# Pumping the next chunk's work at every second head of a linear-attention scan

## The edit

`pump()` is called in front of heads 0, 2, 4, ... 14 only, instead of in front of all 16. The three calls behind the loop stay as they are, as does the loop that empties the generator after the stage.

```diff
             slot_dv = [P.snap("dv")] * 2
             for hh in range(H):
-                pump()
+                if hh % 2 == 0:
+                    pump()
                 sl = hh % 2
                 base = sl * 1024
```

## The program it belongs to

```python
x = x + _layernorm(attn(_layernorm(x), ...))
x = x + _layernorm(ffn(_layernorm(x), ...))

# attn: 16 heads of 64, features of width 64, causal
q, k, v = split(x @ w_qkv.T + b_qkv)
qf, kf  = features(q), features(k)   # normalize, project, square * exp
kv_cum  = cumsum(kf * v) ; k_cum = cumsum(kf)
out     = (qf . kv_cum) / max(qf . k_cum, 1e-6)
out @ w_out.T + b_out

# ffn: rails of width 16, up to 16,384 hidden, gelu, then w_cproj
```

## The kernel as it stood

| what | before |
|---|---|
| measured time, median of 2 | 4405.25 us (4389.73 to 4420.77) |
| the profiled execution's own time | 4366.5 us |
| its span, slowest core | 4365.0 us |
| spans of the 8 cores | 4328.2 to 4365.0 us |
| mean granted TensorE clock | 0.718 |
| busy PE, DVE, ACT | 2266.8, 1064.0, 775.5 us |

### Its profile

How to read it: one execution, slowest core, us unless ns; L and a number is a source line. 1 busy time by engine, 2 the same in 40 slices (tenths; PEclk the granted TensorE clock), 3 DMA queues, 4 the chain that set the end, 5 groups by cost and what they waited for, 6 DMA issues and landing times.

```text
span 4365.0 us, 30386 instructions; the slowest of 8 cores (4328.2 to 4365.0 us)
## 1 busy us (share of the span) xinstructions
PE 2266.8 (52%) x10368; PEld 1011.2 (23%) x10368; DVE 1064.0 (24%) x1774; ACT 775.5 (18%) x1065; POOL 51.4 (1%) x73
## 2 busy tenths in 40 slices
PE   0334434444434354444444666666665566666665
PEld 0212212222222222222222222222222222222222
DVE  0333333333333333333335100000003200000003
ACT  0211112221121212122110311111111211111111
POOL 1000000000000000000000000000000000000000
PEclk9666666666665666666655778888887678788887
DMA  8000000000000000000001122222223022222221
GB/s 163 5 10 5 5 10 1 0 0 1 1 0 0 1 1 0 0 1 0 1 0 24 22 39 39 39 39 39 39 39 68 10 39 39 39 39 39 39 39 39
DMA packets 55076, 99.55 MB, mean 23 GB/s; under 512 B 2368, under 2 KB 18880, under 8 KB 53824
## 3 DMA queue, kind: packets, MB, share of 16 engines
q0 software_dynamic: 44880, 80.82, 11.4%
q1 hardware_dynamic: 10048, 16.79, 1.2%
HBM read 170.03 MB, written 8.39 MB: 41 GB/s over the span
## 4 chain that ended last, share of the span: by engine, by line
PE 47%; DVE 23%; DMA 11%; ACT 10%; issue 7%; DVEq 2%; ACTq 0%; POOL 0%; SPq 0%; POOLq 0%
PE psB L802 24%; DMA wc<-wcT 8%; PE psA L396 5%; PE psA L765 4%; DVE oacc L820 3%; PE psA L429 3%; DVE qk_bf L406 2%; PE psB L600 2%; DVE railsM L527 2%; DMA xa_bf<-x_carry 2%; PE psA L272 1%; DVE f32s L319 1%; DVE pn_bf L346 1%; DVEq L83 1%; PE psA L339 1%
## 5 line engine op out<-in xcount | busy, mean ns | idle before, releaser
L802 PE MATMUL psB<-hsl,wc 128*128 128x512 bf16 x4096 | 1062.7, 406 | 539.8 <-DMA wc<-wcT 419.5
L802 PEld LDWEIGHTS psB<-hsl,wc 128*128 128x128 bf16 x4096 | 376.7, 102 | 1088.1 <-issue 764.6
L776 ACT ACTIVATE hsl<-psA 128x512 bf16<-128x512 f32 x512 | 306.2, 598 | 1348.0 <-PE psA L765 1345.7
L820 DVE TENSOR_TENSOR oacc<-oacc,psB 128x2048 f32<-128x2048 f32 x56 | 128.1, 2288 | 1433.1 <-PE psB L802 1433.1
L396 PE MATMUL psA<-ln_bf,wqkv_bf 128*128 128x256 bf16 x1536 | 243.5, 335 | 85.1 <-DVEq L83 85.1
L266 PE MATMUL psA<-xa_bf,allones_bf 128*128 128x256 bf16 x256 | 59.1, 409 | 376.8 <-DMA xa_bf<-x_carry 214.6
L765 PE MATMUL psA<-ln,railsM 32*128 32x512 bf16 x512 | 211.8, 416 | 22.8 <-DVEq L83 13.5
L396 PEld LDWEIGHTS psA<-ln_bf,wqkv_bf 128*128 128x128 bf16 x1536 | 180.6, 120 | 143.0 <-issue 91.1
L578 ACT ACTIVATE f32sB<-f32sB 64x256 f32<-64x256 f32 x128 | 53.2, 416 | 822.1 <-DVEq L83 822.1
L429 PE MATMUL psA<-wqkv_bf,ln_bf 128*128 128x512 bf16 x512 | 173.9, 514 | 34.1 <-DVEq L83 34.1
L339 PE MATMUL psA<-qk_bf,omega_bf 64*64 64x256 bf16 x384 | 50.9, 414 | 211.5 <-DVEq L83 211.5
(11 more groups left out here) (150 smaller groups left out, 2023.6 us busy)
## 6 DMA issues: line engine op xcount, KB each, us to landing
wc<-wcT POOLq DMA_DIRECT2D x32, 2048.0 KB, 18.1
x_sb<-x_own SPq DMA_DIRECT2D x8, 1024.0 KB, 23.7
y_out<-oacc SPq DMA_DIRECT2D x8, 1024.0 KB, 4.5
wqkv_bf<-wqkvT POOLq DMA_DIRECT2D x8, 768.0 KB, 49.8
xa_bf<-x_carry POOLq DMA_DIRECT2D x8, 512.0 KB, 5.9
wout_bf<-woutT POOLq DMA_DIRECT2D x8, 256.0 KB, 68.1
rut_bf<-rut POOLq DMA_DIRECT2D x4, 128.0 KB, 5.6
omega_bf<-omega POOLq DMA_DIRECT2D x2, 128.0 KB, 15.9
```

The source lines that it names most:

```text
L776: A_((lambda a, fcl=fcl, zsl=zsl, hb=hb: a.activation(hb[:, fcl * 512:(fcl + 1) * 512], psA[:, zsl * 512:(zsl + 1) * 512], AF.Gelu)), wait ...
L802: t.matmul(psB[:, ob * 512:(ob + 1) * 512], wcbufs[fcl // 8][:, (fcl % 8) * 1024 + obi * 128: (fcl % 8) * 1024 + (obi + 1) * 128], hb[:, f ...
L820: V_((lambda v, g=g, obg=obg: v.tensor_tensor(AP(oacc, obg * 4096 + g * 512, [[8 * 1024, 128], [1024, 4], [1, 512]]), AP(oacc, obg * 4096 ...
```

## Measured

The edit saved 0.51% of the run time.

| what | before | after |
|---|---|---|
| time, median (runs) | 4375.77 us (28) | 4348.61 us (29) |
| ratio after to before | | 0.9949, interval 0.9928 to 0.9971 |
| span, slowest core of the profile | 4365.0 us | 4318.9 us |
| mean granted clock, that core | 0.718 | 0.707 |

The change makes the kernel 0.5% faster: 22 us by the ratio (4375.77 x 0.0051), 13 to 32 us by its interval. The medians lie 27 us apart; they take in all executions, while the ratio leaves out those in a slower state, in which the cores of one die or of both show a lower clock. Here are lines of the page after: the busy totals, and two groups of part 5 (busy, mean ns of one | idle before, releaser).

What follows compares the result with a forecast made beforehand. Where the change acts no engine is full: each head is one chain over DVE, PE and ACT. Gains of 2.0 and 2.3 us a chunk over 7 chunks give 30 us, cut to 27 for the clock: 4378 us, range 4340 to 4412.

Steps and rivals of the forecast that it cites:

- A V pass between heads costs 5.2 us.: Among the heads, a V pass costs DVE a 3.96 us wait plus 1.22 us of eviction, together 5.2 us.
- The pass ahead of the projection costs 3.2 us there.: Before the output projection, the pass fills 3.21 us of PE idling, eviction hidden: 3.2 instead of 5.2, gain 2.0 us.
- The pass behind the projection leaves 2.9 us.: Behind the output projection, 4.73 us of DVE evictions cover the pass, leaving 2.9 instead of 5.2 us, gain 2.3.
- The transposes cost the same in either place.: Moved from the heads to behind the layer norm, they bring DVE the same 1.23 us copy.
- The spread-out passes run at the low clock for longer, 1 to 3 us a chunk.: Among the heads, bare heads between QKV passes may prolong the low clock, costing an estimated 1 to 3 us a chunk.
- the sum of 4.3 us: Predicted gain per chunk from both V-pass slots, 2.0 and 2.3 us, in 7 of 8 main chunks: 30 us.
- The strongest way to the other side: Spread-out passes lose the fast clock wholly, by 4 to 6 us a chunk; gain eaten, time 4410 us.

## Afterwards

### Why the prediction was right, and which of its terms were off

The prediction was 4378 us against 4405 before, 27 us less. Measured, the kernel is 0.5% faster than the one before (ratio 0.9949, 0.9928 to 0.9971), and the time, 4348.61 us, lies in the range of 4340 to 4412. The 4378 itself is 29 us too high, nearly all of it because the time before, 4405.25 us, came from two executions; over 28 it is 4375.77 us.

**The main cause is that the two V projection passes of the next chunk moved from between the heads to behind the loop, ahead of the output projection and behind it, where PE stood idle, and that the matmuls now stand in one dense run at the full clock.** (A V pass is 18 matmuls and one DVE copy of the result out of PSUM, its eviction. A bare head is one with no segment of the next chunk in front of it. A slot is one of the three pump calls behind the loop, which before found nothing left to emit.) In the mean the two passes cost 4.7 and 4.0 us between the heads, and cost 0.9 and 1.5 us in the slots. Pumping at heads 0 to 7, which fills the same slots but spreads nothing, took 193.67 us a chunk; the changed kernel takes 194.17 and the kernel before 198.57. Spreading the segments and leaving the slots behind the loop empty took 199.99. How much is overlap and how much is clock was not separated by a run that takes away one alone; the part of the clock in the projection can be read off, 7.16 us instead of 9.08.

The account of one chunk, from starts in the timelines of core 3, means over seven chunks:

| part of a chunk | before | after |
|---|---|---|
| start of stage B to mask of head 0 | 2.03 | 2.03 |
| heads carrying V, V, transposes | 9.87 + 9.16 + 6.04 = 25.07 | three bare heads, 15.45 |
| the seven heads carrying layer norm, QKV, features | 113.61 | 116.23 |
| other bare heads among the first 15 | 25.77 (5) | 24.45 (5) |
| mask of head 15 to cast of the state | 5.19 | 5.14 |
| cast to start of the projection | 0.61 | 3.38 |
| the projection, to its first eviction | 9.19 | 7.32 |
| start of the evictions to start of the layer norm | 4.96 | 6.42 |
| layer norm with residual | 11.95 | 12.14 |
| to the next stage B | 0.19 | 1.60 |

(After, eight bare heads sum to 39.90 us; 15.45 of them, three at 5.15, are set against the first row.) Leaving out the V passes and transposes saves 9.6 us; the part from the cast on takes 4.0 us more, 30.86 instead of 26.90; the remaining heads take 1.3 us more (2.62 - 1.32): net 4.4 us with rounding, times seven 31 us.

Point by point:

- **"A V pass between heads costs 5.2 us."** Read from one chunk, where the pass began at the low clock. Over seven chunks it costs 4.7 and 4.0 us (9.87 and 9.16 less a bare head's 5.15), because in some chunks the clock was already high: the second V pass of the second main chunk took 4.2 us on PE (3.63 and the bias matmuls, 1138.48 to 1142.64) where the one that was read took 6.4. A term taken from one chunk was too large. The two passes in the kernel before, core 3, as the windows have them (PE, PEld, DVE, ACT, POOL, granted clock: 1.00 and 0.64), and the PE rows of the short one:

```profile
1138.50:1142.60 4.10, 4.10 (x21) 1.59 (x20) 1.05 (x3) 0.84 (x2) 0.00 (x0) 1.00 0.00 0
2132.00:2138.30 6.30, 6.30 (x21) 2.15 (x19) 1.05 (x3) 0.83 (x2) 0.00 (x0) 0.64 0.00 0
```
```profile
1138.48 3.63 PE L429 MATMUL psA<-wqkv_bf,ln_bf 128*128 128x512 bf16 x16
1142.04 0.60 PE L437 MATMUL psA<-railsM 1*128 1x512 bf16 x2
```

- **"The pass ahead of the projection costs 3.2 us there."** The overlap was right: the projection starts 2.8 us later. But the pass also leaves it the full clock, and it takes 7.16 instead of 9.08 us on average. The net is 0.9 us. The prediction named this and put up to 1.5 us on it, outside the sum; it is 1.9. With a single V pass there, the projection took 7.16 us in each of the seven chunks.
- **"The pass behind the projection leaves 2.9 us."** It was priced at the 6.4 us that it took at the mixed clock. Behind the projection the clock is 1.00, it takes 4.15 us, less than the 4.73 us of evictions, and only its eviction is left: 1.4 us, 1.5 in the mean.
- **"The transposes cost the same in either place."** Nearly. Among the heads they cost 0.9 us, because the head's own matmuls kept DVE waiting 1.41 us there, right behind a V pass, where a bare head waits 2.05; behind the layer norm their copy costs 1.4 us. This is half a microsecond on the wrong side.
- **"The spread-out passes run at the low clock for longer, 1 to 3 us a chunk."** Right in direction. Against the kernel before, the seven heads with layer norm, QKV and features and the bare heads took 1.3 us a chunk more, the lower end. But part of that isn't the spreading: with the pump at heads 0 to 7, where nothing is spread, the same seven heads took 114.1 us instead of 113.6, and with it at heads 0 to 8 they took 114.4 and 114.5. Against pumping at heads 0 to 7 spreading costs 0.7 us among the heads and 0.5 us a chunk in all, less than the 1 to 3, in one profiled execution each. Where it lies against the kernel before: the second QKV pass for q with its head went from 9.7 to 10.9 us, the two feature passes with theirs from 29.3 to 29.9; some bare heads behind a pass fell from 5.14 to 4.6.

The total came out closer than its terms, and that was luck. The two slots were priced 3.7 us too high (6.1 instead of 2.4), and against that stand the V passes between heads, priced 1.7 us too high, the 1.3 us more in the other heads, which the sum of 4.3 us left out, and 0.7 us for the transposes and a layer norm that took 0.2 us longer. 4.3 + 3.7 - 1.7 - 1.3 - 0.7 gives 4.3, against 4.4 measured.

The strongest way to the other side, a full loss of the fast clock worth 4 to 6 us a chunk, did not happen.

### What to carry to other kernels

When a generator feeds work into the gaps of a loop, look for its empty calls: here a pass with a long PE run gained by standing where PE waited on other engines and its eviction fell under another matmul run. (Which segment gains most from a slot wasn't tested; the order of the segments was the same in every run.) Price a slot by what the clock is there, not by the duration that the same segment has elsewhere, and take the mean over the repetitions. Filling the slots is what paid here, and keeping the other segments adjacent (pump at the first eight heads) kept 0.5 us a chunk more in the profile than alternating them. Whether it is faster in measured time isn't shown: 0.9877 of the kernel before, with an interval of 0.9781 to 0.9973 that holds the 0.9949 of the changed kernel.

### What the runs showed of the hardware

- The same 64 matmuls of the projection took 7.16 us in all seven chunks whenever a V pass ran just ahead, and 8.45 to 10.04 us when PE had idled for 3.2 us: the granted clock was 1.00 from the start in the first case, 0.50 to 0.61 over the first 3.5 us in the second (0.50 in the chunks of 10.0 us, 0.58 in the one of 8.55 and 0.61 in one of 8.45). Without the pass the length varied with the chunk though the instructions were the same.
- With both V passes behind the loop the chunks became more regular: 196.3 to 201.3 us before, 192.2 to 194.8 after. Before, what varied was the heads with a V pass (7.5 to 10.3 us for the second) and the projection (8.55 to 10.04). A steady projection alone wasn't enough: with one V pass ahead of it and the other still among the heads it took 7.16 us in every chunk, and the chunks still took 194.6 to 199.2 us.
- The FFN part, whose code no run changed, differed between executions by its wait for weights: 386.4 to 437.1 us on core 3. That range is wider than the whole effect of the change, so the profile's total span (46 us less) overstates it and the stretch has to be read by itself.
